# A four-layer graph network: a ring of 32 gathered tiles with the third message part in the gathered words, 84 hit matrices, and GpSimd ending stages by its own waits

## What was changed

The ring holds 32 tiles, eight batches, in place of 16, with one semaphore for each of its eight batches. The tail buffer is gone: VectorE writes the third part into the lower bfloat16 halves of the gathered words, whose upper halves are the first part, and TensorE reads it from there. There are 84 hit matrices (80 in l0a), of which 16 are made ahead of the first batch and up to 11 behind each; the limit on how far they run ahead of a batch goes from 88 to 72. The slot of a hit matrix is turned, so that the last step's matrix lies at the end of the buffer, or just below the node stage's memory in l0a. Behind a node stage GpSimd no longer drains: it waits for the counts of its own last operations and then counts the stage's end.

```diff
-RING = 16
-HITS = 100
-HITS_PAIR = 96
+RING = 32
+FLIGHT = RING // K
+HITS = 84
+HITS_PAIR = 80
 NEED = 104 - RING
...
-                self.tail = [held(f"tail{name}{n}", [P, RING, 2 * D], BF16) for n in range(1 + pair)]
...
+                self.turn = ((base - at) // (2 * ROWS) - STEPS) % hits
+
+            def slot(self, i):
+
+                return (i + self.turn) % self.hits
 
             def free_below(self, end):
 
                 first, last = (base - self.hit_at) // (2 * ROWS), -(-(end - self.hit_at) // (2 * ROWS))
-                return 1 + max(i for i in range(STEPS) if first <= i % self.hits < last)
+                return 1 + max(i for i in range(STEPS) if first <= self.slot(i) < last)
...
-                    if b >= 4:
-                        j = b - 4
+                    if b >= FLIGHT:
+                        j = b - FLIGHT
...
-                            .then_inc(s[f"got{b % 4}"].sem, 16)
+                            .then_inc(s[f"got{b % FLIGHT}"].sem, 16)
...
-            def beside(work):
+            def beside(phase, last, work):
+
                 work()
-                stage_end(pool)
+                for name in last:
+                    held(*node_s[phase][name](GROUPS))
+                pool.sem_inc(s_stage, 1)
...
-            beside(lambda: pipeline(pool, GROUPS, 8, [(add_x, 4), (join, 8), (power("d1", 0, "var", "rstd"), 12)]))
+            beside("d1", ("add", "x2", "rstd"), lambda: pipeline(pool, GROUPS, 8, [(add_x, 4), (join, 8), (power("d1", 0, "var", "rstd"), 12)]))
...
-                        dve.tensor_scalar(hit[:, i % HITS, :], node_of[:, :], node_at[by][:, i:i + 1], None, ALU.is_equal)\
+                        dve.tensor_scalar(hit[:, w.slot(i), :], node_of[:, :], node_at[by][:, i:i + 1], None, ALU.is_equal)\
...
-                hits(32)
+                def lower(buf, b):
+                    return buf[:, (b * K) % RING:(b * K) % RING + K, 0:2 * D:2]
+
+                hits(16)
                 for b in range(BATCHES):
-                    dve.wait_ge(*s[f"got{b % 4}"](64 * (b // 4 + 1)))
+                    dve.wait_ge(*s[f"got{b % FLIGHT}"](64 * (b // FLIGHT + 1)))
...
-                        last = dve.tensor_tensor(four(w.tail[n], b)[:, :, 0:D], four(w.rest[n], b), upper(w.rest_hi[n], b), ALU.subtract)
+                        last = dve.tensor_tensor(lower(w.got_hi[n], b), four(w.rest[n], b), upper(w.rest_hi[n], b), ALU.subtract)
                     last.then_inc(s["msg"].sem, 1)
-                    hits(min(32 + 18 * (b + 1), b * K + K + NEED))
+                    hits(min(16 + 11 * (b + 1), b * K + K + NEED))
...
                         for part in (w.got_hi[h][:, bass.ds(slot, 1), 1:2 * D:2], w.rest_hi[h][:, bass.ds(slot, 1), 1:2 * D:2],
-                                     w.tail[h][:, bass.ds(slot, 1), 0:D]):
-                            last = pe.matmul(into, part.rearrange("p a d -> p (a d)"), w.hit[:, i % w.hits, :], start=False, stop=False,
+                                     w.got_hi[h][:, bass.ds(slot, 1), 0:2 * D:2]):
+                            last = pe.matmul(into, part.rearrange("p a d -> p (a d)"), w.hit[:, w.slot(i), :], start=False, stop=False,
                                              skip_group_check=True)
```

More of the change, by code:

```diff
@@ L264, in __init__ @@
                 self.rest_hi = [buf[:, :, :].bitcast(BF16) for buf in self.rest]
-                self.hit_at, self.evac_at, self.end = at, held.at - (1 + pair) * evacs * ROWS * 4, held.at
+                self.hit_at, self.end = at, held.at
+                self.turn = ((base - at) // (2 * ROWS) - STEPS) % hits
+            def slot(self, i):
+                return (i + self.turn) % self.hits
             def free_below(self, end):
                 first, last = (base - self.hit_at) // (2 * ROWS), -(-(end - self.hit_at) // (2 * ROWS))
-                return 1 + max(i for i in range(STEPS) if first <= i % self.hits < last)
+                return 1 + max(i for i in range(STEPS) if first <= self.slot(i) < last)
         single = Window("", base, HITS, EVAC, False)
@@ L349, in program @@
         s_stage = sem("s_stage")
-        rel_got = [sem(f"rel_got{b}") for b in range(4)]
         rel_put = [sem(f"rel_put{b}") for b in range(4)]
@@ L375, in edge_totals @@
                     "refl": BATCHES * (rel_loads > 0)}
+            for b in range(FLIGHT):
+                made[f"got{b}"] = 64 * len(range(b, BATCHES, FLIGHT))
+                made[f"rel{b}"] = 16 * w.pair * len(range(b, BATCHES, FLIGHT))
             for b in range(4):
-                made[f"got{b}"] = 64 * len(range(b, BATCHES, 4))
-                made[f"rel{b}"] = rel_loads * len(range(b, BATCHES, 4))
-                made[f"pair{b}"] = 16 * w.pair * len(range(b, BATCHES, 4))
+                made[f"rel{b}"] += rel_loads * len(range(b, BATCHES, 4))
             for b in range(w.evacs):
@@ L551, in edges @@
                     for b in range(BATCHES):
-                        if b >= 4:
-                            sp.wait_ge(*s["free"](b - 3))
+                        if b >= FLIGHT:
+                            sp.wait_ge(*s["free"](b - FLIGHT + 1))
                         at = b * K % RING
                         sp.dma_start(paired.got[1][:, at:at + K, :].bitcast(I32), attr[:, b * K:b * K + K, FIELDS:FIELDS + D])\
-                          .then_inc(s[f"pair{b % 4}"].sem, 16)
+                          .then_inc(s[f"rel{b % FLIGHT}"].sem, 16)
                 if name == "l0b":
@@ L757, in rel_rows @@
                                             in_offset=bass.IndirectOffsetOnAxis(ap=sorted_by["dst"][:, b * K + k, TYPE:TYPE + 1], axis=0))\
-                        .then_inc(rel_got[b % 4], 16)
+                        .then_inc(s_scat[b % 4], 16)
             def rel_store(b):
-                held(rel_got[b % 4], 64 * (b // 4 + 1))
+                held(s_scat[b % 4], base_of(2, b % 4) + 64 * (b // 4 + 1))
                 pool.dma_start(rel_edge_d[:, b * K:(b + 1) * K, :], rel_get[:, b % 4, :, :]).then_inc(rel_put[b % 4], 16)
@@ L779, in d2 @@
                     held(rel_put[b], 16 * len(range(b, BATCHES, 4)))
-            def beside(work):
+            def beside(phase, last, work):
                 work()
-                stage_end(pool)
+                for name in last:
+                    held(*node_s[phase][name](GROUPS))
+                pool.sem_inc(s_stage, 1)
             edges("l0a", 1)
-            beside(lambda: scatter("src", as_turned))
+            beside("d0", (), lambda: scatter("src", as_turned))
             edges("l0b", 2)
-            beside(lambda: pipeline(pool, GROUPS, 8, [(add_x, 4), (join, 8), (power("d1", 0, "var", "rstd"), 12)]))
+            beside("d1", ("add", "x2", "rstd"), lambda: pipeline(pool, GROUPS, 8, [(add_x, 4), (join, 8), (power("d1", 0, "var", "rstd"), 12)]))
             edges("l1", 3)
-            beside(d2)
+            beside("d2", ("hrs", "rstd", "rstd2"), d2)
             edges("l3a", 4)
-            beside(lambda: pipeline(pool, GROUPS, 8, [(scale("d3a", 0), 8), (power("d3a", 0, "var", "rstd"), 6)]))
+            beside("d3a", ("scaled", "rstd"), lambda: pipeline(pool, GROUPS, 8, [(scale("d3a", 0), 8), (power("d3a", 0, "var", "rstd"), 6)]))
             edges("l3b", 5)
-            beside(lambda: pipeline(pool, GROUPS, 8, [(scale("d3b", 1), 8), (power("d3b", 0, "var", "rstd"), 6),
+            beside("d3b", ("scaled", "rstd", "rstd2"), lambda: pipeline(pool, GROUPS, 8, [(scale("d3b", 1), 8), (power("d3b", 0, "var", "rstd"), 6),
                                                       (power("d3b", 2, "o2", "rstd2"), 10)]))
@@ L1083, in edges @@
                     if w.pair:
-                        dve.wait_ge(*s[f"pair{b % 4}"](16 * (b // 4 + 1)))
+                        dve.wait_ge(*s[f"rel{b % FLIGHT}"](16 * (b // FLIGHT + 1)))
                     for n in range(1 + w.pair):
```

## The program it belongs to

```python
# layer 0, twice
msg = x[src] * ew[:, None]
agg = segment_sum(msg, dst) + x
neigh = agg / cnt[:, None]
out = x @ Ws.T + bs + neigh @ Wn.T + bn + bias          # then leaky relu; at the end x @ W_agg.T + b_agg
# layer 1
msg_sum = segment_sum(x[col] @ W_msg + b_msg, row)      # row = src, col = dst
h = relu(concatenate([x @ W_lin + b_lin, msg_sum / max(counts, 1)[:, None]], 1) @ W_upd + b_upd)
# layer 2
aggregated = segment_sum(edge_attr, dst)
out = silu(layer_norm(concatenate([x, aggregated], -1) @ W1 + b1)) @ W2 + b2 + x
# layer 3, twice
h_rel = rel[etype]
h_ref = x[src] - 2.0 * sum(x[src] * h_rel, 1) * h_rel
out = layer_norm(segment_sum(h_ref, tgt) / max(deg, 1)[:, None] @ W.T + x)
# between all layers
x = layernorm(x + layer(x))
```

## Where the time went without the edit

| | |
|---|---|
| time, median of 3 runs | 4855.6 us (4854.41 to 4859.4) |
| the profiled execution's own time | 4845.18 us, span 4843.4 us |
| busy of the span | TensorE 78%, VectorE 71%, GpSimd 61%, ScalarE 45% |
| granted TensorE clock, mean | 0.906 of full speed |

### One profiled run, no edit

One profiled execution on the slowest core, in us unless ns is written; L12 is line 12 of the kernel. 1 busy time (PEld: TensorE's weight loads), 2 busy tenths in 40 slices (PEclk: granted clock), 3 DMA queues, 4 the chain that ended last, 5 costly groups with the idle time before them and its releaser, 6 DMA issues.

```text
span 4843.4 us, 90246 instructions
## 1 busy us (share of the span) xinstructions
PE 3797.9 (78%) x18858; PEld 2298.2 (47%) x18858; DVE 3427.3 (71%) x13253; ACT 2170.3 (45%) x4510; POOL 2933.3 (61%) x3411
## 2 busy tenths in 40 slices
PE   2255799988677999677899999997578774778776
PEld 1012344477423555332588888886223442234443
DVE  5348965355655677843588888888876888778898
ACT  0000046633225788533355555555045663256666
POOL 4650354365566799766455555555565776666887
PEclk6556899999889999898999999999799997999998
DMA  3340256677424787434344444342356774467775
GB/s 87 100 70 6 61 175 223 240 236 231 149 93 153 265 264 263 152 128 133 134 126 130 127 128 131 122 132 91 98 170 226 243 233 127 141 196 246 228 240 192
DMA packets 522494, 785.64 MB, mean 162 GB/s; under 512 B 127956, under 2 KB 182883, under 8 KB 522043
## 3 DMA queue, kind: packets, MB, share of 16 engines
q1 hardware_dynamic: 305178, 506.78, 32.9%
q10 hardware_dynamic: 162769, 169.41, 10.4%
q0 software_dynamic: 54096, 104.47, 7.5%
HBM read 468.04 MB, written 311.51 MB: 161 GB/s over the span
## 4 chain that ended last, share of the span: by engine, by line
PE 45%; DVE 20%; issue 13%; POOL 8%; DVEq 6%; DMA 3%; another core or an unknown queue 2%; ACT 1%; POOLq 1%; ACTq 0%; SPq 0%; PEldq 0%
PE ps L1525 17%; DVEq L68 5%; DVE stat L1105 4%; PE ps L1676 3%; PE ps L1677 3%; PE ps L1697 3%; POOL got L708 3%; PE ps L1458 3%; DVE hit L1054 3%; POOL x2T L723 2%; PE ps L1655 2%; PE ps L1686 2%; POOL rstd L743 2%; PE ps L1656 2%
## 5 line engine op out<-in xcount | busy, mean ns | idle before, releaser
L743 POOL TENSOR_TENSOR rstd<-vare,neg_half 128x4 f32<-128x4 f32 x686 | 697.8, 1017 | 485.3 <-DVE vare L1118 484.1
L1525 PE MATMUL ps<-hit,got 128*128 128x512 bf16 x1172 | 487.2, 416 | 394.9 <-issue 135.9
L1293 ACT ACTIVATE evac<-ps 128x512 f32<-128x512 f32 x392 | 233.9, 597 | 851.9 <-PE ps L1525 617.7
L1146 DVE TENSOR_TENSOR nT<-sums,ps 128x512 f32<-128x512 f32 x490 | 336.0, 686 | 300.1 <-issue 95.9
L708 POOL DMA_INDIRECT got<-nodes_l,sorted_by_dst x392 | 396.9, 1012 | 245.8 <-issue 113.5
L1525 PE MATMUL ps<-hit,rest 128*128 128x512 bf16 x1172 | 486.5, 415 | 23.0 <-issue 21.2
L1525 PE MATMUL ps<-hit,tail 128*128 128x512 bf16 x1172 | 484.5, 413 | 16.6 <-issue 14.9
L1278 ACT ACTIVATE ps<-zeros 128x512 f32<-128x512 f32 x588 | 344.8, 599 | 203.3 <-DVEq L425 170.1
L1525 PEld LDWEIGHTS ps<-hit,got 128*128 x1172 | 121.3, 103 | 659.0 <-issue 574.9
L708 POOL DMA_INDIRECT got_pair<-in_x,sorted_by_dst x196 | 202.4, 1033 | 365.6 <-DVEq L425 190.1
L658 POOL DMA_INDIRECT records_by_src<-record,place_src x196 | 201.5, 1028 | 166.2 <-PE ps L1558 90.8
(11 more groups left out here) (276 smaller groups left out, 10351.7 us busy)
## 6 DMA issues: line engine op xcount, KB each, us to landing
nodes_l<-xout SPq DMA_DIRECT2D x196, 256.0 KB
xin<-nodes_l SPq DMA_DIRECT2D x196, 256.0 KB
sums<-sums_l SPq DMA_DIRECT2D x196, 256.0 KB
sums_l0a<-evac_pair ACTq DMA_DIRECT2D x98, 256.0 KB
sums_l<-evac_pair ACTq DMA_DIRECT2D x98, 256.0 KB
sums<-sums_l0a SPq DMA_DIRECT2D x98, 256.0 KB
sums_l0b<-evac ACTq DMA_DIRECT2D x98, 256.0 KB
sums<-sums_l0b SPq DMA_DIRECT2D x98, 256.0 KB
```

The source lines that it names most:

```text
L743: pool.tensor_tensor(rstd[:, n, at, :], vare[:, n, at, :], neg_half[:, :], ALU.pow)\
L1146: dve.tensor_tensor(nT[:, slot % 4, :], sums[:, slot, :], ps[:, bank + slot % banks, :], ALU.mult).then_inc(s["nT"].sem, 1)
L1293: act.activation(w.evac[h][:, slot, :], ps[:, BANKS * h + g % BANKS, :], ACT.Copy).then_inc(s["out"].sem, 1)
L1525: last = pe.matmul(into, part.rearrange("p a d -> p (a d)"), w.hit[:, i % w.hits, :], start=False, stop=False, skip_group_check=True)
```

## Forecast, written ahead of the run

GpSimd's gather issue was taken as nearly the limit, with a bubble from the short ring (VectorE bounds the last edge stage): 4855.6 - 135 - 16 - 6, about 4700 us, put at 4710 for TensorE's lower clock, range 4640 to 4790.

## On the chip

Change in run time: +0.94%.

The changed kernel takes 4899.15 us (median, 4890.76 to 4906.61) beside 4855.01 us for the kernel before: a ratio of 1.0094, 95% interval 1.0076 to 1.0112. It is slower by 44 us, where 145 us less was forecast.

A forecast was written before the change was run, and what follows sets the result against it.

The forecast's parts named there:

- 60% of 226.3 us: Four unpaired edge stages: of GpSimd's 226.3 us waiting for TensorE to free ring slots, 60 per cent comes back, 135 us less.
- the floor of a stage: From 1300 to 1610 us: 188.6 us of GpSimd issue plus 50.1 us of small gaps, about 240 where 310 are spent.
- the loop argument: Unpaired edge stages: the loop through the four-batch ring is too short; doubling it to eight lets GpSimd run on.
- The paired stage: First edge stage: TensorE is busy 350 of 355 us, so the 120.7 us that GpSimd waits there cost nothing.
- The boundaries: Stage ends: waits on GpSimd's own results replace its 8.97 us drain, 4 us for each of four boundaries, 16 us less.
- The 16 matrices ahead of the first batch: Stage starts: making 16 instead of 32 gives some 3 us for each of four until first gathers limit it, 6 us less.
- The third part written into the gathered words is free: Edge stages: the strided write costs VectorE and the weight load nothing visible, as their neighbours are strided already.
- The strongest way to the other side: Edge stages: shorter lead of 84 matrices and strided third part make TensorE wait 50 us more each, 4880 us; slower 0.04.
- The clock: Whole kernel: the forecast was put at 4710 us instead of about 4700 for what is lost in TensorE's lower clock.

## Review

### Why the prediction was wrong

- **What was forecast.** 4710 us, in a range of 4640 to 4790, with 0.93 for faster. Measured were 4899.15 us, ratio 1.0094. The direction was wrong.
- **The main cause.** The larger ring let GpSimd run further ahead of TensorE, and while GpSimd gathers, every step of VectorE and TensorE can become slow: 0.70 or 1.40 us from one instruction to the next, or a stop. In the first stage with relations (l3a) the unbroken run of gathers at the start went from 20 to 40, and a stop of 10 us with 8 VectorE instructions became one of 20 us with 7. GpSimd's waits for a free slot were the pauses in which the others caught up. Over the five edge stages, operations on registers in TensorE's sequencer that took 0.6 to 1.6 us instead of some 0.03 rose from 218 to 272, 42 us more in all, and the stages became 74 us longer. With the larger ring and everything else of the change in place, but GpSimd held four batches ahead of TensorE (five and six at a stage's end), the ratio to the kernel before was 0.9994 in place of 1.0094: the extra lead cost 1.0%, some 49 us, with an interval of 37 to 60. That rests on the times; the one trace of that kernel, from another chip, has only 25 us less in its edge stages.
- **The step that failed: 60% of 226.3 us.** I took the 226.3 us that GpSimd waited for TensorE to free slots as a bubble that the ring made and would give back, 135 us of it. The waits did shrink, to 166.2 us, and the gathers ended 7 to 16 us earlier in each unpaired stage. But TensorE had become no faster; it only lay further behind, and worked 46 us instead of 20 on beyond the last gather of the second stage, l0b. In the middle of l1 its pace was 1.03 us for three matmuls before and 1.04 after, where 0.78 us were possible when half the gathers were left out; that kernel took 4694.61 us. I had set the floor of a stage by GpSimd's issue work, 240 us, as if the engines ran at their own speed beside it. The sign was in the profile before. Ahead of the matmuls on the first part in the unpaired stages stood more idle time that the profile puts down to nobody ("issue") than to VectorE's third part or its hit matrices, and I had not asked what it was:

```profile
L1525 PE MATMUL ps<-hit,got 128*128 128x512 bf16 x1172 | 487.2, 416 | 394.9 <-issue 135.9 <-DVE tail L1089 126.8 <-DVE hit L1054 107.3
```

- **Where the loop argument holds.** With 12 tiles in flight instead of 16 the kernel before took 2.31% longer, so the ring's length had been binding just below the size it had. A wait that a shorter ring lengthens is no proof that a longer one pays.
- **The paired stage.** I said that GpSimd's wait in the first, paired stage costs nothing and gave that stage no change. It too became longer, 410.2 us after 398.6: some 27 us behind its first gather TensorE's matmuls went into the gait of 0.70 and 1.40 us.
- **The boundaries: the total came out, partly by luck.** I took GpSimd's drain, 8.97 us at one boundary, less the landing of the last store, as 4 us for each of four boundaries, 16 us. The kernel before with this part alone took 4840.89 us, 15.5 us less by its ratio of 0.9968 (8 to 23 us by the interval). But the boundaries are not alike: with this part alone the way from GpSimd's last operation to the next first gather became 4.05, 0.66 and 4.84 us shorter at three, and not at all at the first, some 9 us in the trace. The 16 us that the four gaps between the changed kernel's edge stages lost are not this term alone: 9 of them are first steps that came earlier behind the first gather.
- **The 16 matrices ahead of the first batch, 6 us.** The first step did come earlier, 9.8 instead of 12.4 us behind the first gather in l0b, but step 16 came at 59.1 instead of 42.0 us. With 32 matrices ahead and up to 18 behind each batch put back, the changed kernel took 4902.49 us, the same: this term is nothing either way.
- **The third part written into the gathered words is free.** Nearly: VectorE's write took 739 ns instead of 695. All that is left to the 84 matrices, the third part and two late batches of lead together is some 13 us, less than 25 by the intervals.
- **The strongest way to the other side** was named as TensorE waiting for VectorE because of the 84 matrices and the strided part, 4880 us. The time came out near there, for another reason: the same matrices and the same strided part with the old lead ended level with the kernel before.
- **The clock.** I took 10 us for a lower clock. In the first 60 us of l1 it was 0.59 in place of 0.78, with TensorE busy for 24.6 us of them in place of 35.7; over the rest of that stage it was the same within 0.01. In l3a it stayed lower for longer: 0.80 in place of 0.87 in the 90 us behind the first 60. Over the whole kernel it was 0.895 in place of 0.906. What it cost by itself no run separates.

What stays open: by what way the gathers slow the other engines' steps, and whether it is GpSimd's making of descriptors or the gathers' packets. With half the gathers both became fewer, and no run separates them. Open too is why the trace of the larger ring with the old lead still has 264 slow register operations.

### What to carry to other kernels

A producer's wait for a free buffer isn't a bubble to be removed until the consumer is shown to be short of input: look whether its data lie ready, and at what its own idle time says. Where GpSimd issues many indirect DMAs beside other engines, count the short idle times put down to "issue" on those engines (a long one can be a wait that the profile could not name), look for starts at even steps of 0.7 us, and try fewer gathers, or a lead just long enough for the loop, before a larger ring. Find that length from both sides: here 12 tiles in flight cost 2.31% and 32 cost 1.0%, each against about 16, and a larger buffer does not oblige one to fill it.

### What the runs showed of the hardware

- While GpSimd gathers, TensorE and VectorE at times start instructions 0.70 or 1.40 us apart without waiting for anything that the profile shows, and VectorE stood up to 10.48 us. In the changed kernel the first slow register operation of TensorE's sequencer came 15 to 21 us behind a stage's first gather, and in l3a VectorE was back when the unbroken run ended, 51 us behind it.
- It reaches single operations on registers in TensorE's sequencer: 0.70 us in place of some 0.03. In the kernel before 218 of 7479 in the edge stages were slow, and none of 2019 elsewhere; with 12 tiles in flight in place of 16, 39; in the changed kernel 272. One execution, that of the larger ring with a lead that grows, has 77 elsewhere too, from 221 to 339 us, while GpSimd issues the scatters of the sort, which end at 339 us.
- Halving the gathers beyond the first 32 of a stage took 204.5 us off a kernel, in one run, whose other work was unchanged, with 3 slow register operations in place of 191 beyond the stages' first 60 us, and TensorE's granted clock at 1.00 in the middle of l1 instead of 0.89.
- A drain of GpSimd behind a node stage lasted 7.56, 7.83, 4.31 and 8.96 us at the four boundaries, and waits for the counts of GpSimd's own last operations in its place took 15.5 us off the kernel.
